# Recurrence weights issued ahead of the left-over rows, and a value copy moved behind the last score difference

### Which function is being tuned?

```python
xn = _layernorm(x, axis=-1)
s = linear_recurrence(xn)       # Bu = xn @ B_norm.T ; h_t = lambda * h_(t-1) + Bu_t ; y = Re(h @ C.T) + D * xn
g = _silu(attention(xn) + moe(xn))   # 16 heads of width 8, softmax over all 2048 keys; 8 experts, top 2
x = x + s * g
```

### Which lines change?

Two places are edited.

- In `layer0_sync` the three DMAs `BT`, `CT` and `D_col` move from behind pair 2's key DMAs to behind pair 1's, ahead of the wait for the drained turn and the two DMAs of `left_rows`.
- In ACT's list of the stage ahead of the loop, the rule "after each `s`, every value tile that PE has made" becomes "after an `s`, value tile 0 if it is made and not yet copied". Tiles 1 and 2 are then copied by the loop that stood behind already.

```diff
--- before.py
+++ after.py
@@ -547,14 +547,14 @@
                 for part in range(3):
                     load_k(p, slice(0, S), part, k_loaded[p])
                 if p == 1:
+                    sp.dma_start(BT[:, :], BT_in).then_inc(rec_loaded, 16)
+                    sp.dma_start(CT[:, :, :], CT_in.rearrange("a k m -> k a m")).then_inc(rec_loaded, 16)
+                    sp.dma_start(D_col[:, :], D_in).then_inc(rec_loaded, 16)
                     sp.wait_ge(ring_drained, drains(job_index("turn_left", 0)))
                     for g in range(2):
                         sp.dma_start(qop[64 * g:64 * g + SHIFT, :, LEFT:NQ],
                                      left_rows[:, :].rearrange("a (b g n) -> a b g n", g=2, n=NLEFT)[:, :, g, :])\
                           .then_inc(left_loaded, 16)
-            sp.dma_start(BT[:, :], BT_in).then_inc(rec_loaded, 16)
-            sp.dma_start(CT[:, :, :], CT_in.rearrange("a k m -> k a m")).then_inc(rec_loaded, 16)
-            sp.dma_start(D_col[:, :], D_in).then_inc(rec_loaded, 16)
             for p in range(3, NP0):
                 for part in range(3):
                     load_k(p, slice(0, S), part, k_loaded[p])
@@ -824,7 +824,7 @@
                     first = JOBS[j][2]
                     for n in range(first, first + (2 if SCANS[first][1] < 4 else 1)):
                         copy_scan(n)
-                    while taken < made:
+                    if taken == 0 and made > 0:
                         drain_v(taken)
                         taken += 1
             while taken < last_v:
```

### Where does the old version spend its time?

How to read it: one execution, slowest core, us unless ns; L and a number is a source line. 1 busy time by engine, 2 the same in 40 slices (tenths; PEclk the granted TensorE clock), 3 DMA queues, 4 the chain that set the end, 5 groups by cost and what they waited for, 6 DMA issues and landing times.

```text
span 231.4 us, 4839 instructions; the slowest of 8 cores (226.6 to 231.4 us)
## 1 busy us (share of the span) xinstructions
PE 209.2 (90%) x1690; PEld 104.7 (45%) x1690; DVE 169.1 (73%) x449; ACT 152.1 (66%) x299; POOL 108.7 (47%) x204
## 2 busy tenths in 40 slices
PE   6279997898999999999999999999979989999993
PEld 6254435322223223233222332455528647778882
DVE  3796686469879899899999999782178354666772
ACT  4436765546877786888998879584663478564630
POOL 5045878999999999990000490003000022343220
PEclk9957999859999999999999999999999999999999
DMA  4960354666500777730003300000000000000000
GB/s 125 182 99 16 75 124 89 111 104 103 95 3 0 171 241 202 259 139 3 0 3 119 155 3 1 3 1 3 0 0 3 0 0 0 3 0 3 3 0 26
DMA packets 11927, 14.27 MB, mean 62 GB/s; under 512 B 2573, under 2 KB 10302, under 8 KB 11390
## 3 DMA queue, kind: packets, MB, share of 16 engines
q1 hardware_dynamic: 10582, 13.05, 23.6%
q10 hardware_dynamic: 1320, 0.90, 1.4%
HBM read 8.21 MB, written 0.40 MB: 37 GB/s over the span
## 4 chain that ended last, share of the span: by engine, by line
PE 65%; DVE 18%; ACT 5%; DMA 4%; SPq 3%; issue 3%; DVEq 0%
DVE tile_max L1220 14%; PE ps L1092 12%; PE ps L1078 8%; PE ps L934 6%; PE ps L1565 4%; DMA x_sb<-x_in 3%; PE ps L1548 3%; PE ps L930 3%; PE ps L966 3%; PE ps L1535 3%; PE ps L1045 3%; PE ps L1041 2%; PE ps L508 2%; PE ps L904 2%; PE ps L1577 2%
## 5 line engine op out<-in xcount | busy, mean ns | idle before, releaser
L847 ACT ACTIVATE probs<-ps 128x656 f32<-128x656 f32 x128 | 85.4, 716 | 27.1 <-PE ps L1078 26.0
L1220 DVE TENSOR_REDUCE tile_max<-ps 128x1 f32<-128x512 f32 x140 | 88.2, 685 | 11.1 <-PE ps L934 9.4
L1092 PE MATMUL ps<-probs,arena 128*9 128x328 f32 x512 | 48.0, 447 | 0.3 <-ACT probs L847 0.2
L1477 POOL TENSOR_TENSOR rot_x<-rot_x,rinv 128x408 f32<-128x408 f32 x16 | 13.5, 866 | 50.4 <-DVE rinv L1691 50.4
L1078 PE MATMUL ps<-qop,arena 64*128 64x328 bf16 x256 | 35.6, 310 | 1.4 <-ACT probs L847 1.4
L934 PE MATMUL ps<-arena,qop 64*128 64x512 bf16 x128 | 25.0, 389 | 3.2 <-DVE tile_max L1220 1.9
L1078 PEld LDWEIGHTS ps<-qop,arena 64*128 64x128 bf16 x256 | 11.2, 94 | 29.2 <-ACT probs L847 21.6
L711 POOL TENSOR_TENSOR partsK<-partsK,xqT 128x256 f32<-128x256 f32 x12 | 8.3, 733 | 26.1 <-DMA partsK<-gate_rows 26.1
L1617 ACT ACTIVATE rot_x<-rot_x,nmax 128x204 f32<-128x204 f32 x32 | 14.5, 455 | 5.1 <-DVE nmax L1683 5.1
L934 PEld LDWEIGHTS ps<-arena,qop 64*128 64x128 bf16 x128 | 7.6, 94 | 19.9 <-DVE tile_max L1220 13.7
L1683 DVE CUSTOM_DVE_ANT_0 rot_x<-ps,masks 128x204 f32<-128x204 f32 x32 | 9.9, 367 | 7.3 <-PE ps L1535 7.3
(11 more groups left out here) (212 smaller groups left out, 375.2 us busy)
## 6 DMA issues: line engine op xcount, KB each, us to landing
arena<-partsK SPq DMA_DIRECT2D x42, 64.0 KB, 2.4
wqkv_sb<-wqkv_in SPq DMA_DIRECT2D x1, 1536.0 KB, 9.5
partsK<-gate_rows SPq DMA_DIRECT2D x1, 1536.0 KB, 6.1
w_in<-rot_x SPq DMA_DIRECT2D x2, 528.0 KB, 5.9
x_sb<-keep_in SPq DMA_DIRECT2D x1, 1056.0 KB, 11.3
x_sb<-x_in SPq DMA_DIRECT2D x4, 256.0 KB, 7.9
arena<-ones SPq DMA_DIRECT2D x2, 512.0 KB, 12.5
we_sb<-we_in SPq DMA_DIRECT2D x1, 512.0 KB
```

Source lines behind the costliest of these rows:

```text
L847: act.activation(probs[:, e % NPROBS, :, :], exp_ps[e % 2], ACT.Exp, scale=SC0).then_inc(probs_ready, 1)
L1092: mm = pe.matmul(av_ps[32 * j:32 * j + SUM, :], vst[:, KPS * kk + i, 2 * p + g, :], probs[:, (2 * s + i) % NPROBS, g, :], start=(kk == 0), ...
L1220: dve.tensor_reduce(to, ring(j), AX.X, ALU.max).then_inc(ring_drained, 1)
L1477: pool.tensor_tensor(p, p, rinv1[:, n % NSLOT, :].unsqueeze(2).broadcast_to([P, 2, KW]), ALU.mult)\
```

### How fast was the old version?

| | |
|---|---|
| median of 3 runs, us | 231.01 (230.99 to 231.42) |
| the profiled execution: its own time, us | 233.13 |
| its span on the slowest core (core 4), us | 231.4 |
| spans of the 8 cores, us | 226.6 to 231.4 |
| PE busy, share of the span | 209.2 us, 90% |
| DVE busy | 169.1 us, 73% |
| ACT busy | 152.1 us, 66% |
| POOL busy | 108.7 us, 47% |
| chain that ended last, by engine | PE 65%, DVE 18%, ACT 5%, DMA 4%, SPq 3%, issue 3% |

### What did the forecast say?

TensorE's waits for D_col (1.07) and ahead of turn 0 (0.28 recoverable) bound it; removing 1.35 gave 229.66 from the median, or 228.64 with core 2's clock gain; the profiled execution gave 229.35. Forecast 229.0 us, range 228.3 to 230.3.

### What happened to the run time?

The kernel now needs 1.1% less time.

The changed kernel takes 228.62 us (median, 227.93 to 228.93); the kernel before, run beside it, 231.21. The ratio is 0.9885, 95% interval 0.9852 to 0.9917. The forecast was 229.0, with a range of 228.3 to 230.3. Executions in which the cores of one die ran slower, at a lower clock, are left out of the medians and ratios, and of e8 and e9, which had no others, only the four cores of the other die are read.

What follows compares the result with a forecast made beforehand.

Steps and rivals of the forecast that it cites:

- The sync engine: Ahead of the first projection: issuing D_col earlier removes TensorE's whole wait for it, 1.07 us on core 4.
- The gap: Sync queue between pair 1's keys and the drained turn's wait: 1.64 us on core 4, for three issues of 1.61.
- the rival that they don't fit: The three DMAs overrun the sync queue's gap on some cores, costing no more than 0.28 us; no chance of its own.
- the cover that was worked out for it: Left-over rows, issued by 37.60 at the latest, have 4.70 us until the first score tile; cost taken as zero.
- Carried whole: From turn 0 to the end: delays pass on whole, 15.43 and 15.44 on cores 0 and 3 without the wait.
- The two cores of the prediction: Cores 3 and 4, taking 172.02 and 172.12 us from the join of pair 1 to the end.
- ScalarE: Ahead of turn 0: difference 9 copied 0.48 us earlier; VectorE's idle bracket of 0.28 taken as gain, ends zero and 0.48.
- The clock: Behind the D_col wait: closing it keeps TensorE's clock, worth 2.43 us on core 4, 1.02 on core 2.
- two sums: Whole kernel: 228.64 us from the median with core 2's clock gain, and 229.35 from the profiled execution.
- The sum of 229.35: Profiled execution on core 4: 231.4 less 1.35 of waits and 2.43 of clock, plus 1.73 around the span.
- The rival in which the clock falls all the same: Behind the logits: only the waits go and the clock still falls, 229.7 us; chance 0.20.
- Slower by a fall on cores that kept the clock: From the projection on: new waits for ScalarE and VectorE drop the clock by up to 2.43, 232.1 us; chance 0.06.

Runs made afterwards that it cites:

- e8: Changed kernel with pair 1's first two maximum tiles ahead of turn 0 and three fillers behind it, not four; turn 0 to join 14.79 or 14.80 on four readable cores.
- e9: The changed kernel again, run for comparison on the same chip; turn 0 to the join of pair 1 15.48 or 15.49 on the four readable cores.
- e2: Kernel before with only ScalarE's new value-tile rule: 231.84 us against 231.27, ratio 1.0042.
- e3: Kernel before with four filling matmuls of 512 columns ahead of the first projection, the wait for D_col left in place: 229.96 us against 231.27, ratio 0.9951.
- e1: Changed kernel with ScalarE's old rule, so the sync engine's edit alone: 228.90 us against 231.27 of the kernel before, ratio 0.9908.
- e5: Changed kernel with its four filling matmuls ahead of turn 0 instead of behind it: 228.22 us, ratio 0.9862 to the kernel before.
- e10: Changed kernel with pair 1's first two maximum tiles ahead of turn 0 and three fillers behind it, on another chip: 227.70 us, ratio 0.9852 to the kernel before.
- e4: Changed kernel without the four filling matmuls behind turn 0: 229.67 us against 231.27 of the kernel before, ratio 0.9932.
- e6: Changed kernel with pair 1's first two maximum tiles ahead of turn 0 and two fillers behind it, not four: 228.19 us, ratio 0.9865 to the kernel before.

### Why was the prediction right, point by point?

**The sync engine.** Right in what it is worth: `D_col` was long there, and no core waits for it. The gap, 0.03 wider than the three issues by the prediction's own working, was read on one core, and the prediction said that others could leave less. On cores 0, 4 and 6 the three overran it and the left-over rows were issued 0.5 to 0.7 late, so the rival that they don't fit came true on three cores; it cost nothing, as the cover that was worked out for it said.

**Carried whole.** Right. Before the change the four cores that kept the clock (0, 1, 3 and 7) gave 15.43 or 15.44; after it all eight give 15.47 to 15.49. The 0.05 is the sum of two differences. From turn 0 to the projection, less the wait, core 0 took 43.81 - 39.02 - 1.49 = 3.30 before, and core 2 takes 41.67 - 38.52 = 3.15 now: the wait cost 0.15 more than its bracket. The projection to the join takes 12.31 to 12.33 instead of 12.13. The projection now stands closer to the second maximum group; that VectorE's drains hold this group is likely, but no row shows it. From the join to the end the eight cores took 171.65 to 172.20 before and 171.44 to 172.48 after, on average 171.9 and 172.1. The two cores of the prediction, 0.1 apart, were closer than the eight are, but nothing clear of this spread is given back.

**ScalarE.** Right in kind and small in size: I took VectorE's bracket, 0.28; the wait ahead of turn 0 fell by 1.32 - 0.94 = 0.38. The bracket counts from the end of the short instruction that reads the maximum out, which overlaps the next drain where the drains follow each other; the start-to-start distance of 0.61 was the row to take. In the time of the whole the edit is hardly seen: 228.90 with the sync edit alone, 228.62, 228.89 and 228.35 with both, on different chips. The trace shows the 0.38; that it is worth something in the median isn't shown. e2 shows what the prediction left out, though its two edits met at the same wait: without the sync edit this one is worth less than nothing.

**The clock.** Right in direction, and the term that was probably sized too small. I left the median's share open between nothing and 1.02 and took about 0.66 by choosing 229.0 between two sums. e3 puts it at about 1.1, though its interval (0.5 to 1.7) takes in 0.66. Together, 1.1 of clock, 1.06 of wait and what ScalarE's 0.38 is worth come near the 2.6 measured, where the forecast had 2.0. The choice leaned on a reading that doesn't hold: that core 4, at 231.4, had an unusually long fall. The slowest core's mean clock was 0.970 or less in 20 of the 44 executions of the kernel before on three chips (beside e1, e5 and e10), so a long fall was common, and part of what set core 4 apart was its late turn 0 (40.34, against 37.72 to 39.95 on the others). The sum of 229.35 carries that late start too, so that 229.0 lay within 0.4 of the result is partly luck. The rival in which the clock falls all the same is out by e1 and the trace after. The Trainium skill's "TensorE: Matmul & The Clock Gate" has both readings, in "HAM oscillation — how this bites in real kernels" and in "A second HAM failure mode: psum-queue depth-cycling"; the second tells of short idles between groups of matmuls, frequent ones in its kernel, that make the clock swing. This case is nearer to the second: the clock fell behind a wait of 1.07 on core 4, and e1 and e3 show that it keeps up where that wait is gone or filled.

**Slower by a fall on cores that kept the clock.** It didn't come with the change. But e4 shows that the rival's place was well chosen: four fillers fewer, with everything else as changed, and five cores fall in that very stretch.

### What carries over to other kernels?

Read a wait on all cores before pricing it: where its length differs from core to core and the time behind it differs by the same amount, it is carried whole and its removal will be too. An order edit that only brings an engine sooner to a wait with a fixed end gains nothing until the end is moved, so edits on one chain have to be priced together. And where TensorE waits even briefly, look at the granted clock behind the wait: here filling a wait (1.1) was worth as much as then removing it (1.06).

### What did the runs show of the hardware that was not expected?

Matmuls that do nothing but fill a wait gave back 0.49% of the time (e3), and taking four of them out of another place cost about 1 us, though it shortened the stretch by 0.55 on every core that kept the clock (e4). A fall from 2.4 to 1.2 GHz cost a core in this stretch either about 1.0 to 1.3 us (core 2 before, 16.46 instead of 15.43; core 7 of e4, 16.13 instead of 14.93; core 4 of e6, 16.06 instead of 14.79) or 2.4 to 2.5 (core 4 before, 17.87; core 3 of e4, 17.41), with the same instructions. The same order of work also left some cores at full clock and others not, in one execution: four of eight fell before, five in e4, three in e5. It is not the length of the wait that decides which: before, the cores with 0.98, 1.07, 1.14 and 1.23 fell, and those with 0.95, 1.11, 1.41 and 1.49 did not. What does was not tried.
